# Later transposes, new orders of the first tiles, and rope and norm of 48 K tiles on VectorE in place of GpSimd

## The chip, the cores and the metric

The kernel runs on all 8 cores of one Trainium2 chip (trn2). Each core computes one of the 8 sequences of the batch, from the same weights, and nothing passes between the cores. The metric is the device time of the slowest core in microseconds.

## The reference

One pre-norm transformer layer on x of 8 x 2048 x 2048 (float32): attention with a compressed key and value path, then a feed-forward of width 8192 with a quantised gelu. Cut to what matters:

```python
def layernorm(x): return (x - mean(x)) / sqrt(var(x) + 1e-5)
def rmsnorm(x, w): return x * rsqrt(mean(x * x) + 1e-6) * w        # over the 128 of a head

# attention: 16 heads of 128, S = 2048
x_ = layernorm(x)
q = rmsnorm((x_ @ wq).reshape(b, s, 16, 128), q_norm_w)
latent = x_ @ w_kv_down                                            # 2048 -> 512
v = latent @ wv
q = concat([rope(q[..., :64]), q[..., 64:]])
k = rmsnorm(concat([rope(latent @ w_k_rope), latent @ w_k_nope]), k_norm_w)
attn = softmax(causal(q @ k.T / sqrt(128)))
x = x + (attn @ v) @ wo

# feed-forward
h = layernorm(x) @ W1.T
a = gelu(clip(round(h / 0.1), -32768, 32767) * 0.1)
x = x + a @ W2.T
```

## The kernel before

**Tiles and stages.** A token tile is 128 tokens; 16 of them (numbered t or c) make the sequence. Heads are taken in four groups of four. A Q tile or K tile is the projection of one token tile for one head group (128 x 512, one PSUM bank), a V tile likewise; a latent tile (kind L) is the 512 latent columns of a token tile. All projections stand in the list PROJ with a kind, a head group, a tile and the slot in which they end, and BANK gives each its PSUM bank.

The program runs through slots. Slots -15 to -1 are the front: slot -15 holds latent tiles 0 to 3 and Q tiles 0 to 3 of group 0, whose weights arrive in quarters (d_kv, d_q0); each of slots -14 to -3 holds one latent tile, one Q tile, one or two K tiles and one V tile of group 0, and slots -2 and -1 the rest. Slots 0 to 293 are attention: slot n issues one group of four score tiles (128 keys by 256 queries), the exp of that group on ScalarE, and two slots later the product with V. Into these slots plan() puts the projections of groups 1 to 3, a quarter of a Q tile or a whole K or V tile at a time, because the keys and values of a group may be overwritten only as the group before is done with them: K and V tiles come close together at slots 52 to 75, 123 to 147 and 194 to 219, Q tiles between these. Slots from 236 on hold the first output projections. Behind attention come the other output projections, the second layernorm and the feed-forward.

**The life of a Q or K tile** (number m in the list NT). TensorE projects it. ScalarE's evac() squares it into sqf (one buffer) and copies it into tok (four buffers, m % 4). VectorE's reduce_rope() sums the squares (s_sq), adds eps (s_red) and, if ON_DVE[m], applies rope: four operations on rt1 and rt2. GpSimd's root() takes the power -1/2 (s_rs). The norm, two multiplies on tok, is VectorE's norm() if ON_DVE[m]; otherwise GpSimd runs key_rope(), root() and key_norm() for it, with gt1 and gt2. TensorE's trans() transposes tok into bank 7, the only bank for that, and VectorE's t_out() writes it to kT or qT with the head weight. Every transpose waits until the one before has been evacuated (s_TE).

**The order around the change is written out for every engine.** RED gives the slot in which VectorE reduces (and GpSimd roots) tile m: the one behind its projection. NORM gives the slot of VectorE's norm, two behind. TSLOT gives the slot of the transpose: three behind for a Q tile, four for a K tile, special for the front. TSEQ sorts these transposes with those of the attention outputs (kind "o") and T_AT lists them by slot. FIRST_S and LAST_S hold the first and last slot in which a group's K tile is used. Each engine walks through the slots in program order; none runs ahead of a wait:

- SyncE's sync_prog() loads x tiles; tile 5 waits for d_q0[1], tile 6 for d_q0[3].
- GpSimd's gpsimd_prog() issues the casting weight loads and runs ln_pow (for layernorm), root and the K tiles' work. RED_LATE are the four Q tiles of slot -15.
- VectorE's vector_prog() has stats(k), shift(k) and ln_copy(k) of the layernorm of tile k, and, behind stats(6), reduce_rope and norm of the four RED_LATE tiles, with one ln_copy, one shift and two t_out between them. Its loop over slots -13 to -1 follows, then the loop over attention: av_out, mask, v_copy, norm, t_out, reduce_rope in each slot.
- ScalarE's scalar_prog() has apply(k) and first_half(k) of the layernorm, evac(), and in each attention slot the exp, then evac(). An evac's square waits for the reduce of the tile before it.
- TensorE's tensor_prog() has ln_t(k), the layernorm transposes, and in an attention slot score, then trans and piece in turn, then weigh.

64 Q and 64 K tiles pass through this. In the kernel before, all Q tiles and K tiles 10, 12 and 14 of group 0 are on VectorE, 61 K tiles on GpSimd.

Of the kernel before, what the change touches and what calls it, by code (L numbers as in the profile page):

```python
# [225 lines left out]
ON_DVE = [PROJ[e][0] == "Q" or (PROJ[e][1] == 0 and PROJ[e][2] in (10, 12, 14)) for e in NT]  # L226
# [6 lines left out]
for _m, _e in enumerate(NT):  # L233
    _k, _g, _t, _s = PROJ[_e]
    if _s == -15:
        RED_LATE.append(_m)
        TSLOT[_m] = -14 if _t < 2 else -13
        continue
    RED.setdefault(_s + 1, []).append(_m)
    if _s < 0:  # L240
        TSLOT[_m] = {13: -2, 14: -1, 15: 1}.get(_t, _s + 1) if _k == "K" else _s + 1
    else:
        NORM.setdefault(_s + 2 if ON_DVE[_m] else _s + 1, []).append(_m)
        TSLOT[_m] = _s + (3 if _k == "Q" else 4)

# [90 lines left out]
def build_nc():  # L336
# [111 lines left out]
    with contextlib.ExitStack() as stk:  # L448
# [81 lines left out]
        def sync_prog(sy):  # L530
# [12 lines left out]
            for c in range(4, 16):  # L543
                if c == 4:
                    sy.wait_ge(d_kv[3], 16)
                if c == 5:
                    sy.wait_ge(d_q0[1], 16)
                if c == 6:
                    sy.wait_ge(d_q0[3], 16)
                sy.wait_ge(s_ln, XPREV[c] + 1)  # L550
                load_x(c)
# [55 lines left out]
        def gpsimd_prog(g):  # L607
# [41 lines left out]
            def key_rope(m):  # L649
                b = tok[m % 4]  # L650
                tc = PROJ[NT[m]][2]
                xv = view(b, 0, [[128, 4], [16, 2], [1, 16]])
                g.wait_ge(s_tk, m + 1)
                if RANK[m] >= 1:
                    g.wait_ge(s_ng, RANK[m])
                g.tensor_tensor(gt1, xv, view(ck, tc * 16, [[0, 4], [0, 2], [1, 16]]), OP.mult)
                g.tensor_tensor(gt2, xv, view(sk, tc * 16, [[0, 4], [0, 2], [1, 16]]), OP.mult
                                ).then_inc(s_g1, 1)
                g.wait_ge(s_g1, RANK[m] + 1)
                g.tensor_tensor(gt1[:, :, 0, :], gt1[:, :, 0, :], gt2[:, :, 1, :], OP.add)  # L660
                g.tensor_tensor(gt1[:, :, 1, :], gt1[:, :, 1, :], gt2[:, :, 0, :], OP.subtract
                                ).then_inc(s_g2, 1)
# [6 lines left out]
            def key_norm(m):  # L669
# [13 lines left out]
            for k in range(4, 7):  # L683
                ln_pow(k)
            for m in RED_LATE:
                root(m)
            for s in range(-14, END):
                c = s - P0
                for m in RED.get(s, []):
                    if not ON_DVE[m]:  # L690
                        key_rope(m)
                    root(m)
                    if not ON_DVE[m]:
                        key_norm(m)
# [47 lines left out]
        def vector_prog(v):  # L742
# [204 lines left out]
            ln_copy(4)  # L947
            stats(6)
            v.wait_ge(s_cst, 3)
            for j in range(4):  # L950
                if j == 2:
                    ln_copy(5)
                    t_out(*T_AT[-14][0])
                if j == 3:
                    shift(6)
                    t_out(*T_AT[-14][1])
                reduce_rope(RED_LATE[j])
                norm(RED_LATE[j])
            stats(7)
            for s in range(-13, 0):  # L960
                c = s - P0
                if c + 2 < 16:
                    shift(c + 2)
                evs = T_AT.get(s, [])
                red = RED.get(s, [])
# [10 lines left out]
                if c + 1 < 16:  # L976
                    ln_copy(c + 1)
                for kind, a, b in evs[:1]:
                    t_out(kind, a, b)
# [7 lines left out]
                for kind, a, b in evs[1:]:  # L987
# [78 lines left out]
        def scalar_prog(s):  # L1066
# [50 lines left out]
            for c in range(4, 18):  # L1117
                for j, e in enumerate(ENDED.get(c + P0, [])):
# [6 lines left out]
            s.wait_ge(s_nb, 1)  # L1125
# [39 lines left out]
        def tensor_prog(t):  # L1165
# [180 lines left out]
            for p in range(4):  # L1346
                if p == 2:
# [185 lines left out]
```

## Time and profile before

| | |
|---|---|
| median of 3 runs | 2834.56 us (2832.78 to 2924.06) |
| profiled execution | 2833.17 us |
| its span on the slowest core (core 2) | 2831.6 us |
| spans of all cores | 2824.2 to 2831.6 us |
| TensorE (PE) busy | 2719.0 us, 96% |
| VectorE (DVE) busy | 952.8 us, 34% |
| ScalarE (ACT) busy | 698.5 us, 25% |
| GpSimd (POOL) busy | 409.6 us, 14% |

Busy times and all rows are those of one profiled execution, on its slowest core, counted from the first instruction. Slots -15 to -1 are about the first 218 us, attention lasts to about 890 us, and the rest is the output projections and the feed-forward. Shares over the whole span say little of the first third, in which the engines share the work; the rows further down take it apart. PEclk is the granted clock of TensorE as a part of full speed: 1.0 is 2.4 GHz and 0.5 is 1.2 GHz.

### The profile page before, as it was taken

The numbers are of one execution on the slowest core, as the hardware profiler recorded it, in microseconds if no ns is written. First come the engines' busy times: TensorE is split into PE (matmuls) and PEld (weight loads), VectorE is DVE, ScalarE is ACT, GpSimd is POOL, SyncE is SP. The second block draws the span as 40 slices with busy tenths as digits, with TensorE's granted clock in tenths as the row PEclk, the third lists the DMA queues.
The fourth block names the chain that finished last, engine by engine and source line by source line (L and its number), as shares of the span: only waits on it lengthen the run. The fifth ranks groups of instructions, "written<-read, shape, count | busy, mean of one in ns | idle before, by whom it ended". The sixth has DMA issues, their size and how long they took to land.

```text
span 2831.6 us, 45836 instructions; the slowest of 8 cores (2824.2 to 2831.6 us)
## 1 busy us (share of the span) xinstructions
PE 2719.0 (96%) x16095; PEld 1417.9 (50%) x16384; DVE 952.8 (34%) x2217; ACT 698.5 (25%) x885; POOL 409.6 (14%) x711
## 2 busy tenths in 40 slices
PE   6889999898899999999999999999999999999999
PEld 4656656565665444444444444444444444444444
DVE  4765665656545543330002331001332001332000
ACT  3546656566653112110001110000111000111000
POOL 1455564735400000000000000000000000000000
PEclk9999999999999999999999999999999999999999
DMA  9138976876986729975655445655445665445562
GB/s 225 61 76 112 106 105 98 113 113 105 151 161 160 214 111 238 227 199 179 185 180 170 150 151 184 196 184 170 150 155 165 200 187 177 150 155 165 182 197 89
DMA packets 114619, 445.63 MB, mean 157 GB/s; under 512 B 13792, under 2 KB 20192, under 8 KB 106208
## 3 DMA queue, kind: packets, MB, share of 16 engines
q1 hardware_dynamic: 90432, 335.72, 38.0%
q0 software_dynamic: 14752, 90.19, 22.5%
q10 hardware_dynamic: 9216, 16.78, 1.8%
q8 instruction: 141, 2.31, 0.3%
q14 instruction: 78, 0.64, 0.1%
HBM read 499.25 MB, written 100.66 MB: 212 GB/s over the span
## 4 chain that ended last, share of the span: by engine, by line
PE 88%; POOL 3%; issue 3%; DVE 2%; DMA 2%; DVEq 1%; ACT 1%; POOLq 0%; SPq 0%; ACTq 0%
PE b L1461 16%; PE sp L1461 16%; PE b L1433 16%; PE sp L1433 16%; PE b L1204 6%; PE sp L1413 5%; PE b L1328 3%; PE sp L1299 3%; PE b L1241 2%; POOL rs L667 2%; DMA wqa<-wqp 1%; PE b L1231 1%; PE b L1256 1%; DVEq L821 1%; PE b L1225 1%
## 5 line engine op out<-in xcount | busy, mean ns | idle before, releaser
L1145 ACT ACTIVATE act<-t 128x512 bf16<-128x512 f32 x256 | 161.1, 629 | 1382.2 <-DVE t L1046 1382.2
L1461 PE MATMUL b<-wr,act 128*128 128x512 bf16 x2008 | 441.2, 379 | 2.1
L1461 PE MATMUL sp<-wr,act 128*128 128x512 bf16 x2008 | 441.2, 379 | 2.1
L1433 PE MATMUL sp<-ln2T,wr 128*128 128x512 bf16 x2006 | 440.3, 379 | 2.2
L1433 PE MATMUL b<-ln2T,wr 128*128 128x512 bf16 x2006 | 440.1, 379 | 2.2
L1132 ACT ACTIVATE pt<-sp,nb 128x1024 bf16<-128x1024 f32 (+2 forms) x288 | 306.6, 1068 | 223.6 <-PE sp L1299 205.1
L1461 PEld LDWEIGHTS b<-wr,act 128*128 128x128 bf16 x2048 | 200.4, 98 | 241.6
L1461 PEld LDWEIGHTS sp<-wr,act 128*128 128x128 bf16 x2048 | 200.4, 98 | 241.6
L1433 PEld LDWEIGHTS b<-ln2T,wr 128*128 128x128 bf16 x2048 | 200.4, 98 | 241.6
L1433 PEld LDWEIGHTS sp<-ln2T,wr 128*128 128x128 bf16 x2048 | 200.3, 98 | 241.4
L1328 PE MATMUL b<-vt,pt 128*128 128x129 bf16 x2176 | 174.0, 221 | 12.1 <-DVE avt L896 11.0
L1328 PEld LDWEIGHTS b<-vt,pt 128*128 128x128 bf16 x2176 | 146.9, 98 | 76.7 <-issue 19.2
L1041 DVE TENSOR_SCALAR t<-b 128x512 f32<-128x512 f32 x128 | 88.5, 692 | 278.3 <-PE b L1433 278.3
L1041 DVE TENSOR_SCALAR t<-sp 128x512 f32<-128x512 f32 x128 | 88.5, 692 | 275.7 <-PE sp L1433 275.7
L667 POOL TENSOR_TENSOR rs<-se,half 128x4 f32<-128x4 f32 x128 | 140.2, 1095 | 253.2 <-DVE se L822 253.2
L1063 DVE TENSOR_TENSOR xr<-sp,xr 128x512 f32<-128x512 f32 x32 | 22.1, 692 | 418.9 <-PE sp L1461 418.9
L1063 DVE TENSOR_TENSOR xr<-b,xr 128x512 f32<-128x512 f32 x32 | 22.1, 692 | 418.8 <-PE b L1461 418.8
L1204 PE MATMUL b<-wqa,lb 128*128 128x512 bf16 x599 | 151.2, 384 | 4.0 <-DVE vt L856 1.8
L1046 DVE TENSOR_SCALAR t<-t 128x512 f32<-128x512 f32 x256 | 109.5, 428 | 42.9 <-issue 42.7
L1299 PE MATMUL sp<-qT,kT 128*128 128x256 bf16 x768 | 120.2, 274 | 0.0
L820 DVE TENSOR_REDUCE ss<-sqf 128x4 f32<-128x512 f32 x128 | 86.7, 678 | 18.7 <-ACT sqf L1093 18.4
L1413 PE MATMUL sp<-lb,qT 128*128 128x512 bf16 x385 | 89.3, 379 | 0.6
(154 smaller groups left out, 2241.7 us busy)
## 6 DMA issues: line engine op xcount, KB each, us to landing
wr<-w1b SPq DMA_DIRECT2D x256, 512.0 KB, 4.0
wr<-w2b SPq DMA_DIRECT2D x256, 512.0 KB, 4.3
w1b<-w1p POOLq DMA_DIRECT2D x64, 512.0 KB, 11.7
w2b<-w2p POOLq DMA_DIRECT2D x64, 512.0 KB, 9.2
xa<-x SPq DMA_DIRECT2D x16, 1024.0 KB, 8.4
xd<-x SPq DMA_DIRECT2D x16, 1024.0 KB, 7.6
x2s<-xd SPq DMA_DIRECT2D x16, 1024.0 KB, 5.1
xr<-x2s SPq DMA_DIRECT2D x64, 256.0 KB, 4.7
```

The source lines that it names most:

```text
L667: g.tensor_tensor(rs[m % 4], se[m % 4], half, OP.pow).then_inc(s_rs, 1)
L820: v.tensor_reduce(ss[m % 4], sqf, axis=AX, op=OP.add).then_inc(s_sq, 1)
L1041: v.tensor_scalar(t1[k % 2], bank[4 * (tb % 2) + fc % 4], M32, -M32, OP.add, OP.add).then_inc(s_f1a, 1)
L1046: v.tensor_scalar(t2[k % 2], t1[k % 2], 32767.0, -32768.0, OP.min, OP.max).then_inc(s_f1b, 1)
L1132: s.activation(pt[n % 3][:, lo:hi], pair[n % 2][:, lo:hi], AF.Exp, bias=nb, scale=ROOT_DK).then_inc(s_exp, 1)
L1145: s.activation(act[:, fc, :], t2[fc % 2], AF.Gelu_apprx_tanh, scale=0.1).then_inc(s_gel, 1)
L1204: return t.matmul(bank[BANK[e]], lb[:, tc, dc, :], (wqb if g == 1 else wqa)[:, dc, :], start=(dc == 0), stop=(dc == 15))
L1299: mm = t.matmul(o[:, p * 256:p * 256 + 256], key, q_block(4 * g + hh, 2 * qq, 2), start=True, stop=True)
L1328: mm = t.matmul(bank[4][:, qc * 129:qc * 129 + 129], pt[n % 3][:, at:at + 128], vt[:, kt, hh, :], start=(first and qc == qcs[0]), stop=(fi ...
L1413: mm = t.matmul(bank[wi % 4], q_block(h, c, 1), wo_of(dq, h), start=(h == 0), stop=(h == 15))
L1433: mm = t.matmul(bank[4 * (tb % 2) + fc % 4], wt[:, dc * 128:(dc + 1) * 128], ln2T[:, dc, (3 - tb) * 512:(4 - tb) * 512], start=(dc == 0), ...
L1461: return t.matmul(bank[b0 + tcl], act[:, fc, tcl * 128:(tcl + 1) * 128], wt[:, fs * 512:(fs + 1) * 512], start=(fc == 0), stop=(fc == 63))
```

## The change

It has seven parts.

1. ON_DVE: all K tiles of groups 1 to 3 (48 of them) go from GpSimd to VectorE; Q tiles 1 and 3 of group 0 go from VectorE to GpSimd, whose key_rope and key_norm become pool_rope and pool_norm and take Q tiles too.
2. TSLOT: K tiles 13 and 14 of group 0 are transposed one slot later (-1 and 0 in place of -2 and -1). A tile of groups 1 to 3 is transposed a slot later where the tile that uses its tok buffer next is projected two slots or more behind the old place, and a K tile is first used two slots or more behind it. That holds for all 48 Q and 45 of the 48 K tiles.
3. SyncE: x tile 6 is loaded when the third quarter of wqa has landed, not the fourth.
4. GpSimd: ln_pow(6) and ln_pow(7) are mixed in with the four RED_LATE tiles.
5. VectorE: the first two RED_LATE tiles stand ahead of stats(6), and what follows up to slot -13 is in a new order.
6. ScalarE: a small exp on posh, which nobody reads afterwards, stands in slot -2; it brings the exp table load there, ahead of the first exp of attention.
7. TensorE: ln_t(4) stands ahead of the fourth quarter of the Q pass, not the third.

```diff
@@ -223,7 +223,8 @@
 V_LATE = [e for e in range(len(PROJ)) if PROJ[e][0] == "V" and PROJ[e][3] >= 0]
 VIDX = {e: i for i, e in enumerate(V_EARLY)}
 VIDX.update({e: i for i, e in enumerate(V_LATE)})
-ON_DVE = [PROJ[e][0] == "Q" or (PROJ[e][1] == 0 and PROJ[e][2] in (10, 12, 14)) for e in NT]
+ON_DVE = [(PROJ[e][0] == "Q" and not (PROJ[e][1] == 0 and PROJ[e][2] in (1, 3))) or
+          (PROJ[e][0] == "K" and (PROJ[e][1] > 0 or PROJ[e][2] in (10, 12, 14))) for e in NT]
 RANK = []
 _c = {True: 0, False: 0}
 for _m in range(len(NT)):
@@ -238,10 +239,13 @@
         continue
     RED.setdefault(_s + 1, []).append(_m)
     if _s < 0:
-        TSLOT[_m] = {13: -2, 14: -1, 15: 1}.get(_t, _s + 1) if _k == "K" else _s + 1
+        TSLOT[_m] = {13: -1, 14: 0, 15: 1}.get(_t, _s + 1) if _k == "K" else _s + 1
     else:
         NORM.setdefault(_s + 2 if ON_DVE[_m] else _s + 1, []).append(_m)
         TSLOT[_m] = _s + (3 if _k == "Q" else 4)
+        _next = PROJ[NT[_m + 4]][3] if _m + 4 < len(NT) else NSLOT
+        if _next >= TSLOT[_m] + 2 and (_k == "Q" or FIRST_S[_g, _t] >= TSLOT[_m] + 2):
+            TSLOT[_m] += 1
 
 
 W_END = {i: PROJ[EIDX["W", 3, 4 * i + 3]][3] for i in range(NWT // 4)}
@@ -546,7 +550,7 @@
                 if c == 5:
                     sy.wait_ge(d_q0[1], 16)
                 if c == 6:
-                    sy.wait_ge(d_q0[3], 16)
+                    sy.wait_ge(d_q0[2], 16)
                 sy.wait_ge(s_ln, XPREV[c] + 1)
                 load_x(c)
 
@@ -646,16 +650,21 @@
             ln_pow(3)
             g.memset(vt[:, :, :, 128:129], 1.0).then_inc(s_cst, 1)
 
-            def key_rope(m):
+            def pool_rope(m):
                 b = tok[m % 4]
-                tc = PROJ[NT[m]][2]
+                kind, q, tc, slot = PROJ[NT[m]]
                 xv = view(b, 0, [[128, 4], [16, 2], [1, 16]])
+                if kind == "Q":
+                    ct = view(cq, tc * 32, [[0, 4], [16, 2], [1, 16]])
+                    st = view(sq, tc * 32, [[0, 4], [16, 2], [1, 16]])
+                else:
+                    ct = view(ck, tc * 16, [[0, 4], [0, 2], [1, 16]])
+                    st = view(sk, tc * 16, [[0, 4], [0, 2], [1, 16]])
                 g.wait_ge(s_tk, m + 1)
                 if RANK[m] >= 1:
                     g.wait_ge(s_ng, RANK[m])
-                g.tensor_tensor(gt1, xv, view(ck, tc * 16, [[0, 4], [0, 2], [1, 16]]), OP.mult)
-                g.tensor_tensor(gt2, xv, view(sk, tc * 16, [[0, 4], [0, 2], [1, 16]]), OP.mult
-                                ).then_inc(s_g1, 1)
+                g.tensor_tensor(gt1, xv, ct, OP.mult)
+                g.tensor_tensor(gt2, xv, st, OP.mult).then_inc(s_g1, 1)
                 g.wait_ge(s_g1, RANK[m] + 1)
                 g.tensor_tensor(gt1[:, :, 0, :], gt1[:, :, 0, :], gt2[:, :, 1, :], OP.add)
                 g.tensor_tensor(gt1[:, :, 1, :], gt1[:, :, 1, :], gt2[:, :, 0, :], OP.subtract
@@ -666,7 +675,7 @@
                 g.wait_ge(s_red, m + 1)
                 g.tensor_tensor(rs[m % 4], se[m % 4], half, OP.pow).then_inc(s_rs, 1)
 
-            def key_norm(m):
+            def pool_norm(m):
                 b = tok[m % 4]
                 g.wait_ge(s_rs, m + 1)
                 g.wait_ge(s_g2, RANK[m] + 1)
@@ -680,18 +689,25 @@
             g.memset(qwc[0:32, :], 1.0).then_inc(s_cst, 1)
             g.wait_ge(s_bnd, 1)
             g.tensor_tensor(brt, bnd, posh, OP.pow).then_inc(s_brt, 1)
-            for k in range(4, 7):
-                ln_pow(k)
-            for m in RED_LATE:
+            ln_pow(4)
+            ln_pow(5)
+            for j, m in enumerate(RED_LATE):
+                if not ON_DVE[m]:
+                    pool_rope(m)
                 root(m)
-            for s in range(-14, END):
+                if not ON_DVE[m]:
+                    pool_norm(m)
+                if j == 1:
+                    ln_pow(6)
+            ln_pow(7)
+            for s in range(-13, END):
                 c = s - P0
                 for m in RED.get(s, []):
                     if not ON_DVE[m]:
-                        key_rope(m)
+                        pool_rope(m)
                     root(m)
                     if not ON_DVE[m]:
-                        key_norm(m)
+                        pool_norm(m)
                 if 0 <= c + 3 < 16:
                     ln_pow(c + 3)
                 if s == -4:
@@ -945,23 +961,34 @@
             stats(5)
             shift(5)
             ln_copy(4)
+            v.wait_ge(s_cst, 3)
+
+            def early(j):
+                reduce_rope(RED_LATE[j])
+                if ON_DVE[RED_LATE[j]]:
+                    norm(RED_LATE[j])
+
+            early(0)
+            early(1)
+            ln_copy(5)
+            t_out(*T_AT[-14][0])
             stats(6)
-            v.wait_ge(s_cst, 3)
-            for j in range(4):
-                if j == 2:
-                    ln_copy(5)
-                    t_out(*T_AT[-14][0])
-                if j == 3:
-                    shift(6)
-                    t_out(*T_AT[-14][1])
-                reduce_rope(RED_LATE[j])
-                norm(RED_LATE[j])
+            early(2)
+            t_out(*T_AT[-14][1])
+            shift(6)
+            early(3)
+            ln_copy(6)
+            t_out(*T_AT[-13][0])
             stats(7)
+            t_out(*T_AT[-13][1])
+            shift(7)
             for s in range(-13, 0):
                 c = s - P0
-                if c + 2 < 16:
+                if 7 < c + 2 < 16:
                     shift(c + 2)
                 evs = T_AT.get(s, [])
+                if s == -13:
+                    evs = evs[2:]
                 red = RED.get(s, [])
                 late = c + 3 >= 16
                 for m in red[:1]:
@@ -973,10 +1000,11 @@
                         reduce_rope(m)
                         if ON_DVE[m]:
                             norm(m)
-                if c + 1 < 16:
+                if 6 < c + 1 < 16:
                     ln_copy(c + 1)
-                for kind, a, b in evs[:1]:
-                    t_out(kind, a, b)
+                if s > -13:
+                    for kind, a, b in evs[:1]:
+                        t_out(kind, a, b)
                 if late:
                     for m in red[1:]:
                         reduce_rope(m)
@@ -984,7 +1012,7 @@
                             norm(m)
                 else:
                     stats(c + 3)
-                for kind, a, b in evs[1:]:
+                for kind, a, b in evs[(0 if s == -13 else 1):]:
                     t_out(kind, a, b)
 
             for n in range(0, END):
@@ -1115,6 +1143,9 @@
             for e in ENDED[-15][4:]:
                 evac(e)
             for c in range(4, 18):
+                if c == 16:
+                    s.wait_ge(s_nb, 1)
+                    s.activation(posh, posh, AF.Exp)
                 for j, e in enumerate(ENDED.get(c + P0, [])):
                     evac(e)
                     if j == 0 and c + 1 < 16:
@@ -1122,7 +1153,6 @@
                         if c + 2 < 16:
                             apply(c + 2)
 
-            s.wait_ge(s_nb, 1)
             for n in range(0, END):
                 if n < NSLOT:
                     lo, hi = exp_span(n)
@@ -1344,7 +1374,7 @@
                     if p == 3:
                         mm.then_inc(s_pj, 1)
             for p in range(4):
-                if p == 2:
+                if p == 3:
                     ln_t(4)
                 t.wait_ge(d_q0[p], 16)
                 for c in range(4):
```

## Rows read from the trace of the kernel before

**Rows 1.** Busy time by stretch (us busy, instructions), granted clock, DMA share, GB/s.

```profile
core 2: us, PE busy (x) PEld busy (x) DVE busy (x) ACT busy (x) POOL busy (x), PEclk, DMA share, GB/s
62.00:100.00 38.00, 28.58 (x290) 20.18 (x291) 28.45 (x80) 15.23 (x22) 13.72 (x20) 0.87 0.38 126
170.00:224.00 54.00, 43.19 (x356) 25.54 (x358) 29.44 (x74) 23.93 (x37) 29.03 (x47) 0.94 0.35 56
224.00:338.00 114.00, 108.03 (x940) 71.49 (x955) 66.34 (x205) 73.93 (x93) 52.89 (x80) 1.00 1.02 121
338.00:402.00 64.00, 56.15 (x480) 36.26 (x486) 46.86 (x124) 37.14 (x49) 44.67 (x83) 0.97 0.67 98
512.00:576.00 64.00, 52.59 (x449) 34.19 (x455) 42.88 (x111) 34.40 (x45) 43.98 (x84) 0.95 0.98 119
686.00:754.00 68.00, 54.95 (x486) 36.56 (x493) 45.58 (x121) 38.06 (x48) 49.58 (x91) 0.97 0.99 140
```

**Rows 2.** Chain of waits in the front: start us, us, what.

```profile
15.92 38.60 DMA wqa<-wqp
54.63 7.85 DMA xa<-x
...
65.71 0.69 DVE ss L820
```

**Rows 3.** Timeline of the front: start us, us, instruction, [idle before, releaser].

```profile
54.56 0.61 PE L1171 MATMUL sp<-ident,lna 128*128 128x128 bf16 x8 [1.72 <-ACT lna L1075]
...
60.10 0.58 ACT L1093 ACTIVATE sqf<-b 128x512 f32<-128x512 f32 x1
...
68.12 0.29 DVE L845 TENSOR_TENSOR tok<-rt,rs 128x128 bf16<-128x128 f32 x1 [0.60 <-POOL rs L667]
...
76.38 3.73 PE L1197 MATMUL b<-lb,wkv 128*128 128x128 bf16 x64 [0.95 <-ACT lb L1102]
...
89.51 0.58 PE L1256 MATMUL b<-ident,tok 128*128 128x128 bf16 x4 [4.83 <-DVE qT L868]
...
95.47 5.10 PE L1197 MATMUL sp<-lb,wkv 128*128 128x128 bf16 x64
```

**Rows 4.** Timeline of the passage into attention.

```profile
213.82 0.59 PE L1256 MATMUL b<-ident,tok 128*128 128x128 bf16 x4 [3.28 <-POOL tok L675]
...
219.66 1.28 ACT L1132 ACT_TABLE_LOAD   x1
```

**Rows 5.** TensorE's waits, 170 to 224 us: us in total, times, longest.

```profile
PE b L1256 <- POOL tok L675: 6.3, 4, 3.3
...
PE b L1256 <- DVE tok L847: 1.4, 1, 1.4
```

**Rows 6.** TensorE's waits, 150 to 900 us.

```profile
PE b L1256 <- POOL tok L675: 14.4, 13, 3.3
...
PE b L1256 <- DVE tok L847: 7.8, 11, 1.4
...
PE b L1256 <- DVE qT L877: 2.6, 6, 0.9
```

**Rows 7.** Chain of waits, 690 to 712 us: GpSimd's K tiles.

```profile
696.45 0.43 POOL gt L656
...
700.66 0.43 POOL gt L656
```

**Rows 8.** Timeline of VectorE around a Q tile's rope and norm.

```profile
340.42 0.29 DVE L834 TENSOR_TENSOR rt<-tok,cq 128x128 f32<-128x128 bf16 x1
...
341.27 0.29 DVE L905 TENSOR_TENSOR pt<-pt,tri 128x256 bf16<-128x256 bf16 x1
...
342.25 0.51 DVE L845 TENSOR_TENSOR tok<-rt,rs 128x128 bf16<-128x128 f32 x1
...
343.15 0.67 DVE L820 TENSOR_REDUCE ss<-sqf 128x4 f32<-128x512 f32 x1
```

**Rows 9.** VectorE by line and shape, 338 to 402 us: busy us, mean ns.

```profile
L905 DVE TENSOR_TENSOR pt<-pt,tri 128x256 bf16<-128x256 bf16 x17 | 6.3, 381 | 0.2
```

**Rows 10.** Line L905, 224 to 754 us: ns least/median/greatest.

```profile
L905 DVE TENSOR_TENSOR pt<-pt,tri x98: 277/292/923, 227.7 to 753.8; 128x256 bf16<-128x256 bf16 x98
```

## The prediction

> **What bounds the kernel now.** I read the busy time by stretch first [rows 1]. TensorE has the most busy time in every stretch and sets the end; the stretches with little of it are the front (28.6 of 38 us, at a granted clock of 0.87), the passage into attention (43.2 of 54 us at 0.94) and the three stretches in which the K and V tiles of the next head group are made back to back (56.2 of 64, 52.6 of 64, 55.0 of 68). I call these three dense; each of the three long stretches between them, where Q tiles are made, is like the third row (108.0 of 114). Behind 860 us nothing that the change touches runs. What can be won is therefore idle time of TensorE ahead of 760 us, and clock: a mean of 0.87 over 38 us is 4.9 us of full speed lost, and with 0.94, 0.97, 0.95 and 0.97 in the four others the sum is about 15 us.
>
> Next come the chain of waits and the timeline at the front [rows 2, 3]. The chain runs through the landing of the last quarter of wqa (15.92 + 38.60 = 54.5 us), then the load of x tile 6 (to 62.5), then the first reduce of a Q tile at 65.71. That reduce needed only ACT's square, which ended at 60.68: it stood behind stats(6) in VectorE's order, and stats(6) behind a transfer that waited for d_q0[3]. TensorE then idles 4.83 us at 89.51 behind a late evacuation, and works at half clock (1.2 in place of 2.4 GHz) behind it. In the passage [rows 4, 5] one transpose, that of K tile 13, waits 3.28 us for GpSimd, and the half clock follows it too. Last, who waited for whom in attention [rows 6].
>
> **The change part by part, front.** ln_t(4) goes behind the third quarter of the Q pass: the 1.72 us that TensorE idles ahead of it [rows 3] are filled by a quarter that had landed, so the Q pass ends at about 60.7 instead of 62.4. VectorE may reduce Q tile 0 at 60.75 instead of 65.71. From there I followed the new order by hand with durations of this stretch (a tile on VectorE 3.1 us from reduce to reduce, its norm begun 2.4 us behind its reduce, as 65.71 and 68.12 show). Tiles 0 and 1 are done by 64.0 and 67.5, the latter on GpSimd. stats(6) now stands behind them, at 66.6 to 69.7; the reduce of tile 2 comes at 69.7, and ACT's evacuations of tile 3 and of the latent tile 4 let first_half(5) end at 73.1. TensorE starts latent tile 5 at 73.2 instead of 76.38. But then stats(7), the evacuation of Q tile 3 and shift(7) stand ahead of the reduce of Q tile 4, which I get at 83.4 against 83.88: TensorE waits about 4.0 us for that tile's norm, and about 3.2 us more for K tile 0, whose transpose needs the evacuation behind stats(8), at 91.5. Latent tile 6 starts at 91.9 instead of 95.47. So 3.6 us are won, and I take 0.4 more for a shorter overlap of the half clock with it: 4 us. Lower bound 1.5 (the half clock, which followed idle time of 4.83 us here, covers all of tile 6), upper 7 (it doesn't come). x tile 6 asked for at d_q0[2] is hidden: it is wanted at 66.6 and landed at 62.5 already. It shares the engines with the last quarter of wqa for the last microsecond; that quarter is wanted at 57.2, 2.7 us later than it landed. Q tiles 1 and 3 on GpSimd cost VectorE nothing and lie beside its other work.
>
> **Into attention.** K tiles 13 and 14 are transposed a slot later: V tiles 13 and 14 fill the 3.28 us, of which I see 0.9 left. K tile 14 then waits about 1.9 us for the evacuation of K tile 13, which VectorE reaches only behind the reduce of K tile 15. The table load of 1.28 us [rows 4] leaves the path to the first exp, as ACT is idle at that point of the last projections. By hand the second score group is issued 1.9 us and the third 1.5 us earlier; with some of the half clock gone I take 2 us, from 0.5 (the wait only moves) to 4 (all of the wait and half of the clock's 3.2 us).
>
> **Transposes one slot later.** Of 96 tiles that are transposed within attention 93 shift by a slot, about 2.4 us in the dense stretches. The transposes wait 7.8 us for VectorE's norm, of which 1.4 are the passage's, and 2.6 us for an evacuation [rows 5, 6]: 9.0 us, each wait under 1.5 us, so a slot covers them. Against that, slots with two or three transposes in them stay as many (23 in place of 25, three of them with three transposes), so waits on the one transposing bank go on. A tok buffer is held a slot longer, but the rule shifts only where the next user ends two slots or more behind. I take 6.5 us, from 3 to 9.
>
> **K tiles of groups 1 to 3 on VectorE.** 48 tiles move. GpSimd takes 4.21 us from one such tile to the next when they queue (696.45 to 700.66) [rows 7], and slots are shorter than that where three K tiles follow each other: there TensorE waited for GpSimd. Over the three dense stretches that is 8.1 us, the 14.4 us of [rows 6] less the 6.3 us of [rows 5]. Gone are these, and of a tile's work only root stays on GpSimd. What comes on VectorE: rope 340.42 to 341.27, 0.85 us, and norm 342.25 to 343.15, 0.90 us, of which 0.2 is GpSimd's interference (its first multiply took 0.51 there and 0.29 at 68.12 [rows 3]), so 1.55 us a tile [rows 8]. Ten tiles in the first dense stretch are 15.5 us on an engine that is busy 46.9 of 64. GpSimd's vector work goes, though, and VectorE's own gets shorter: the mask took 381 ns in this stretch against a least of 277, 17 x 0.104 = 1.8 us [rows 9, 10]. So VectorE needs 60.6 of 64 us, in the second stretch 42.9 + 15.5 - 1.8 = 56.6 of 64, in the third, with eleven tiles, 45.6 + 17.0 - 1.8 = 60.8 of 68: 95, 88 and 89%. At this load in a strict order, its evacuations, masks and av outputs come later, and those are what TensorE waits for in these stretches besides. So I give back half of the 8.1: 4 us gained, from 12 gained (all 8.1 and their clock) to 12 lost (below). In the Q stretches six tiles more are 9 us on 66 of 114 and are hidden.
>
> A rule bears on this. The mask of 277 to 923 ns [rows 10] shows that VectorE is held up at times. The Trainium skill (SBUF — State Buffer, "SBUF: two separate sides") says that an operation of VectorE with two SBUF inputs and one of GpSimd that reads SBUF exclude each other for the whole instruction. [...] The same rule would explain the relief of 1.8 us.
>
> **Sum.** 4 + 2 + 6.5 + 4 = 16.5 us. The profiled execution took 2833.2 us (its span 2831.6), 1.4 us less than the median of the runs, 2834.6. I start half way between the two: 2833.9 - 16.5 = 2817.4 us.
>
> **Rivals.** *VectorE becomes the bound, and the kernel is slower.* Its place is the dense stretches: three K tiles in three consecutive slots ask for about 4.3 us of VectorE each with a slot at 2.4, the reduce comes late, ACT's square waits for it, and the next exp stands behind the square. Price: without the relief, and with 0.9 + 0.85 + 0.1 = 1.85 us a tile, VectorE needs 65.4, 61.4 and 66.0 us. With 0.5 to 1 us of a held exp for each of the 31 tiles the three stretches get 15 to 30 us longer than they are with no gain. It decides from the point where they lose more than the 12.5 us won elsewhere, a good 4 us each; I put it at 20 lost: 2841 us. For it: the share of 95%, and TensorE waiting for ACT's tok already. Against: GpSimd's 4.21 us a tile was longer than VectorE's whole extra. Chance 0.10.
> *The waits only change their name.* The later transposes meet VectorE as late as before, and front and passage give 4: in all 8 us won, 2826 us. For it: more work on the engine that they wait for. Against: it has over 40 us spare in each Q stretch. Chance 0.20.
> *The clock comes back too.* The shorter waits no longer bring half clock in the front, the passage and the dense stretches: of 15 us some 9 return, and 2 more of the waits: 2806 us. For it: each fall of the clock came at or just behind idle time (4.83, 3.28 us). Against: I see 4.0 and 3.2 us left in the front. Chance 0.15.
>
> **How the numbers follow.** The forecast (0.55) has its own range of 2811 to 2823. To hold 8 in 10 the range takes in nearly all of the second rival and the near half of the third: 2808 to 2831. A measurement of this kernel tells about 2% from no change, 57 us; no case reaches that: faster 0.01, same 0.98, slower 0.01.
>
> **What would show it.** Front: the first reduce of a Q tile at 61 us, latent tiles 5 and 6 near 73 and 92 us. Passage: first exp with no table load before it, no wait of 3 us. Q stretches: waits of the transposes for norm under 2 us in all. Dense stretches: no wait for GpSimd's tok, VectorE at 88 to 95%, each stretch 0 to 3 us shorter. It is wrong if a dense stretch is longer than before, if ACT's square waits for reduces there, or if the front's idle times add up to what they were.

## The result, and the profile after

The changed kernel is slower: ratio 1.0105, 95% interval 1.009 to 1.012, which is 30 us; the medians of the comparison were 2865.7 us after and 2834.3 us before. The forecast of 2817.4 us and its range of 2808 to 2831 are missed, and so are the times of all three rivals (2841, 2826 and 2806 us), though the first of them had the direction right. A 1% loss counts as "no change" by the bound of 2%.

The page of the changed kernel, its slowest core (the profiled execution took 2866.8 us):

```profile
span 2865.3 us, 45791 instructions; the slowest of 8 cores (2851.9 to 2865.3 us)
...
PE 2731.6 (95%) x16095; PEld 1424.7 (50%) x16384; DVE 1003.9 (35%) x2493; ACT 697.8 (24%) x886; POOL 291.4 (10%) x435
```

VectorE is busy for 35% of the span, so nothing here looks like a bound; the loss is in a few stretches. To find them I took from each trace the start of the exponential (the instruction of ScalarE that opens each slot) on all eight cores, and their median. Differences to the kernel before, us; the last row is what the changed kernel gains (minus) or loses (plus) from the slot of the column before to this one:

```
slot              0     2    50    75   123   147   193   225   287
before, us    220.1 222.5 331.3 398.2 509.4 572.0 677.9 754.9 881.7
changed        -3.2  -1.0  -0.9 +12.0 +10.5 +19.3 +19.0 +29.3 +29.5
within                     +0.1 +12.9  -1.5  +8.8  -0.3 +10.3  +0.2
```

Slots 50 to 75, 123 to 147 and 193 to 225 are the dense stretches, where K and V tiles of the next head group come back to back. They lose 12.9 + 8.8 + 10.3 = 32.0 us, which is the whole result. The other stretches of attention together give back 1.5 us, and of the front's 3.2 us only 1 is left two slots later.

The rows that answer to [rows 1] (busy us by stretch; the last three lie about where the dense stretches now are, though not to the slot), core 0:

```profile
core 0: us, PE busy (x) PEld busy (x) DVE busy (x) ACT busy (x) POOL busy (x), PEclk, DMA share, GB/s
62.00:100.00 38.00, 28.04 (x262) 20.89 (x262) 26.45 (x69) 16.56 (x25) 19.16 (x32) 0.82 0.35 123
170.00:224.00 54.00, 43.69 (x365) 25.67 (x367) 29.41 (x74) 24.14 (x39) 29.60 (x48) 0.97 0.36 58
224.00:338.00 114.00, 106.94 (x931) 72.23 (x947) 71.25 (x235) 72.51 (x91) 35.26 (x43) 0.99 1.03 123
337.00:410.00 73.00, 57.30 (x447) 35.84 (x454) 56.20 (x180) 35.02 (x46) 19.70 (x23) 0.88 0.55 88
520.00:592.00 72.00, 58.12 (x461) 35.59 (x467) 56.60 (x181) 36.12 (x46) 21.70 (x26) 0.91 0.92 118
697.00:780.00 83.00, 63.49 (x519) 40.30 (x526) 64.63 (x207) 43.06 (x55) 25.73 (x29) 0.94 0.91 129
```

Fixed windows hold other slots in each kernel, so the dense stretches are better compared by their slots. For slots 50 to 75, 123 to 147 and 193 to 225 I took the median of the eight cores each, and added the three up. "Full speed lost" is the length times the share by which the granted clock was below full:

```
                           before   changed
length, us                  206.2     238.1
VectorE busy, us            140.3     178.0
VectorE busy, share           68%       75%
TensorE busy, us            176.1     187.5
full speed lost, us           6.0      15.3
```

Read three things. VectorE's work grew by 38 us, a little less than the 43 that the forecast added (178.0 us for 135.4 in its own windows), and since the stretches grew as well, it is busy for only 75% of them. TensorE does the same matmuls in more time: 20 of the 32 us are idle time of TensorE, and 11 are matmuls that take longer. And its clock fell: in the windows it is 0.88, 0.91 and 0.94, where [rows 1] have 0.97, 0.95 and 0.97, and by the slots 9 us more of full speed are lost. On core 0 it fell three times in the first dense stretch (at 352.6, 376.5 and 396.9 us), each time at or just behind idle time of TensorE of 2.93, 1.91 and 2.29 us, so I take the clock as a part of the loss and not as a cause of its own.

What TensorE waited for in attention (224 to 830 us: us in total, times, longest), changed kernel:

```profile
PE b L1358 <- DVE avt L912: 28.2, 34, 2.8
PE b L1291 <- DVE kT L888: 11.9, 10, 2.3
PE b L1291 <- DVE qT L884: 5.4, 3, 2.9
PE b L1286 <- DVE qT L893: 4.8, 5, 1.3
```

and the kernel before in the same window:

```profile
PE b L1328 <- DVE avt L896: 8.7, 13, 1.4
PE b L1256 <- POOL tok L675: 8.0, 9, 2.0
```

The waits for GpSimd's tok, 8.1 us in the dense stretches before [rows 5, 6], are gone, as are those for VectorE's norm. In their place TensorE waits for VectorE's *outputs*: for avt (the normalised attention output, which frees the one bank that the next unit needs) 28.2 us, where the kernel before had 8.7, and for the evacuations of transposes 22.1 us. ACT's square, the route that my first rival named, waits for VectorE's reduces hardly more than before (10.8 us between 224 and 830 us, 9.5 before).

The timeline shows how this comes about, at one place. VectorE in the first dense stretch (start us, us, instruction, [idle before]):

```profile
391.82 0.29 DVE L850 TENSOR_TENSOR rt<-tok,ck 128x128 f32<-128x128 bf16 x1
...
392.67 0.16 DVE L908 RECIPROCAL rl<-b 128x2 f32<-128x2 f32 x1
392.90 0.42 DVE L912 TENSOR_TENSOR avt<-b,rl 128x256 bf16<-128x256 f32 x1
393.25 0.48 DVE L921 TENSOR_TENSOR pt<-pt,tri 128x256 bf16<-128x256 bf16 x2
393.82 0.29 DVE L861 TENSOR_TENSOR tok<-rt,rs 128x128 bf16<-128x128 f32 x1
394.03 0.55 DVE L863 TENSOR_TENSOR tok<-tok,rs 128x384 bf16<-128x384 bf16 x1
394.50 0.48 DVE L888 TENSOR_SCALAR kT<-b,kwc 128x512 bf16<-128x512 bf16 x1
395.72 0.42 DVE L893 COPY qT<-b 128x512 bf16<-128x512 bf16 x1 [0.74 <-PE b L1291]
...
402.35 0.17 DVE L908 RECIPROCAL rl<-b 128x2 f32<-128x2 f32 x1 [1.30 <-PE b L1358]
```

And TensorE beside it:

```profile
391.92 1.03 PE L1261 MATMUL b<-wv,latT 128*128 128x512 bf16 x4
395.23 0.38 PE L1291 MATMUL b<-ident,avt 128*128 128x128 bf16 x4 [2.29 <-DVE kT L888]
```

From 385.9 us, where the view behind these rows begins, to 394.98, the end of the kT evacuation, VectorE has no idle time that the profile reports. TensorE's transposes of the output need the transposing bank, which is free when the kT evacuation begun at 394.50 has ended; in front of that stand the rope of one K tile (391.82 to 392.67, 0.85 us) and the norm of another (393.82 to 394.50, 0.68 us). TensorE idles 2.29 us, and then VectorE waits for TensorE in its turn: 0.74 us at 395.72, 1.30 at 402.35. So a ring forms: VectorE is late in bursts, TensorE stops, and what TensorE did not do is what VectorE then waits for. This is how a VectorE that is busy for 75% of these stretches can hold TensorE up.

The front, which answers to [rows 3]: VectorE's first Q reduce, the first exponential with its table load ahead of it in ScalarE's order, and TensorE's two late starts.

```profile
62.94 0.69 DVE L836 TENSOR_REDUCE ss<-sqf 128x4 f32<-128x512 f32 x1 [2.20 <-ACT sqf L1121]
```

```profile
214.20 1.28 ACT L1148 ACT_TABLE_LOAD   x1
...
218.47 1.16 ACT L1162 ACTIVATE pt<-sp,nb 128x1024 bf16<-128x1024 f32 x1
220.71 1.11 ACT L1162 ACTIVATE pt<-sp,nb 128x1024 bf16<-128x1024 f32 x1 [1.08 <-PE sp L1329]
```

```profile
74.80 5.36 PE L1227 MATMUL b<-lb,wkv 128*128 128x128 bf16 x64 [2.43 <-ACT lb L1130]
...
90.02 0.59 PE L1286 MATMUL b<-ident,tok 128*128 128x128 bf16 x4 [4.20 <-DVE tok L863]
...
94.47 0.58 PE L1286 MATMUL b<-ident,tok 128*128 128x128 bf16 x4 [2.15 <-DVE qT L884]
94.85 3.40 PE L1227 MATMUL sp<-lb,wkv 128*128 128x128 bf16 x30
```

Latent tile 5 starts at 74.80 us in place of 76.38, but with 64 matmuls in 5.36 us in place of 3.73: the half clock now falls on it too. Tile 6 starts at 94.85 in place of 95.47. In the passage the 3.28 us wait is gone. The first exponential comes early, but the second has to wait for its scores.

### The profile page after: what moved, and what is told of

Its sections match the earlier page's. It is cut to its first block, busy times and chain, and to the rows that moved or that the text cites. A ratio compares the mean times of both kernels' runs of the same rounds, so it can differ in the third digit from the quotient of the medians.

```text
span 2865.3 us, 45791 instructions; the slowest of 8 cores (2851.9 to 2865.3 us)
## 1 busy us (share of the span) xinstructions
PE 2731.6 (95%) x16095; PEld 1424.7 (50%) x16384; DVE 1003.9 (35%) x2493; ACT 697.8 (24%) x886; POOL 291.4 (10%) x435
## 4 chain that ended last, share of the span: by engine, by line
PE 86%; DVE 4%; issue 3%; DVEq 3%; POOL 2%; DMA 2%; ACT 1%; POOLq 0%; ACTq 0%; SPq 0%
PE b L1491 15%; PE sp L1491 15%; PE sp L1463 15%; PE b L1463 15%; PE b L1234 5%; PE sp L1443 5%; PE b L1358 3%; PE sp L1329 3%; PE b L1271 2%; DVEq L837 1%; POOL rs L676 1%; DMA wqa<-wqp 1%; PE b L1227 1%; PE b L1255 1%; PE b L1286 1%
## 5 line engine op out<-in xcount | busy, mean ns | idle before, releaser
L676 POOL TENSOR_TENSOR rs<-se,half 128x4 f32<-128x4 f32 x128 | 146.0, 1141 | 428.2 <-DVE se L838 428.2
L1091 DVE TENSOR_TENSOR xr<-sp,xr 128x512 f32<-128x512 f32 x32 | 22.1, 692 | 418.8 <-PE sp L1491 418.8
L1234 PEld LDWEIGHTS b<-wqa,lb 128*128 128x128 bf16 x640 | 61.1, 99 | 60.3 <-issue 8.9
```

Of the source, the lines that this page charges most:

```text
L676: g.tensor_tensor(rs[m % 4], se[m % 4], half, OP.pow).then_inc(s_rs, 1)
L1234: return t.matmul(bank[BANK[e]], lb[:, tc, dc, :], (wqb if g == 1 else wqa)[:, dc, :], start=(dc == 0), stop=(dc == 15))
```

## The experiments

Theory V: the K tiles' work on VectorE costs the time, as it stands ahead of outputs and evacuations. Theory L: the later transposes cost it. A ratio is always to the kernel before, timed on the same chip; 0.001 is 2.8 us. Where two ratios from different chips are subtracted, this assumes that a change costs the same on each, and by the intervals such a difference is good to 7 to 9 us at best.

**All K tiles of groups 1 to 3 back on GpSimd**, the rest of the change kept:

```
-          (PROJ[e][0] == "K" and (PROJ[e][1] > 0 or PROJ[e][2] in (10, 12, 14))) for e in NT]
+          (PROJ[e][0] == "K" and PROJ[e][1] == 0 and PROJ[e][2] in (10, 12, 14)) for e in NT]
```

> The changed kernel with one part taken back: the 48 K tiles of groups 1 to 3 are on GpSimd again. Theory V (VectorE's load): the changed kernel loses its time in the three stretches of slots 52 to 75, 123 to 147 and 194 to 219, by 13, 9 and 10 us on the median core, because VectorE cannot serve 31 more K tiles there; without them those stretches go back to their old length or under it and the kernel takes 2820 to 2834 us. Theory L (the later transposes): the collisions on the one transposing bank cost the time, three transposes in slots 74, 146 and 218; then most of it stays and this kernel takes 2850 to 2862 us.

Ratio 0.9956 (0.9931 to 0.9982): 0.0149 less than the change, 42 us (by the intervals 34 to 51). TensorE's waits (224 to 830 us):

```profile
PE b L1358 <- DVE avt L912: 13.1, 18, 2.2
PE b L1291 <- DVE kT L888: 5.1, 6, 1.4
```

**The kernel before with only those K tiles on VectorE** (the same condition, the other way round):

> The kernel before with one part of the change alone: K tiles of groups 1 to 3 on VectorE. Theory V: slower by 20 to 35 us, 2855 to 2870 us. Theory L: about as before or a little faster, 2826 to 2838 us, as GpSimd's 8 us of waits in the dense stretches are gone.

Ratio 1.0153 (1.0116 to 1.0191), 43 us slower than before, more than the 20 to 35 expected, with about the same waits as the change:

```profile
PE b L1328 <- DVE avt L896: 25.8, 31, 2.4
PE b L1261 <- DVE kT L872: 14.5, 11, 2.3
```

**The kernel before with only the later transposes:**

```
         TSLOT[_m] = _s + (3 if _k == "Q" else 4)
+        _next = PROJ[NT[_m + 4]][3] if _m + 4 < len(NT) else NSLOT
+        if _next >= TSLOT[_m] + 2 and (_k == "Q" or FIRST_S[_g, _t] >= TSLOT[_m] + 2):
+            TSLOT[_m] += 1
```

> The kernel before with one part of the change alone: the transposes of 93 tiles in attention one slot later. Theory V: faster by 3 to 12 us, 2822 to 2831 us, as the transposes' waits for norm (17 us in all with GpSimd's) are covered. Theory L: slower by 10 us or more, 2845 to 2860 us.

Ratio 0.9955 (0.9937 to 0.9973), 13 us faster, interval 8 to 18.

**The changed kernel without them** (the three lines taken out):

> The changed kernel without the later transposes in attention. Theory V: still slow, 2858 to 2872 us, and the waits of the transposes for VectorE's norm come on top. Theory L: 2828 to 2838 us. A third outcome, 2845 to 2855 us, would say that the two parts cost only together: VectorE late, and slots with two or three transposes to be late for.

Ratio 1.0157 (1.01 to 1.0215), 15 us above the changed kernel by the two ratios, whose intervals overlap; at slot 225 of the profiled executions it is 18 us behind it. Theory L falls: both ways round the later transposes help. The K tiles alone make the loss.

**Where do K tiles cost it?** The condition for K tiles of groups 1 to 3 is now the place of their projection: on VectorE outside the dense stretches (17 tiles) in the first kernel, inside (31) in the second.

```
+DENSE = [(50, 76), (122, 148), (192, 221)]
-          (PROJ[e][0] == "K" and (PROJ[e][1] > 0 or PROJ[e][2] in (10, 12, 14))) for e in NT]
+          (PROJ[e][0] == "K" and (PROJ[e][1] > 0 and not any(a <= PROJ[e][3] < b for a, b in DENSE) or
+                                  PROJ[e][1] == 0 and PROJ[e][2] in (10, 12, 14))) for e in NT]
```

> The changed kernel with the K tiles of groups 1 to 3 split by place: the 17 that are projected outside the three dense stretches stay on VectorE, the 31 inside them (projection slots 50-75, 122-147, 192-220) go back to GpSimd. Theory V1 (the price is paid only where VectorE's list is packed, in the dense stretches, and there nearly all of it): within 5 us of the run with all K tiles on GpSimd, 2823 to 2830 us, ratio 0.996 to 0.999; slots 52-75, 123-147 and 194-220 as long as in that run. Theory V2 (each K tile on VectorE costs about the same, some 0.85 us, wherever it is): 17/48 of 42 us more, 2838 us, ratio 1.002.

Ratio 0.9989 (0.9972 to 1.0005): 0.0033 above the first run, 9 us, between the two forecasts. The intervals of the two overlap, and by the exponentials of the profiled executions they are 1.7 us apart at slot 225 (9.3 and 11.0 us ahead of the kernel before).

> The mirror of the run before: the 31 K tiles of the dense stretches on VectorE, the 17 others on GpSimd, else the changed kernel. Theory V1: 2860 to 2868 us, as the changed kernel, ratio 1.009 to 1.012. Theory V2: 31/48 of 42 us above the 2824 with all on GpSimd, 2851 us, ratio 1.006. If the two halves do not add up to the whole (their sum clearly below 42 us), the loss needs more than load in one stretch.

Ratio 1.009 (1.0074 to 1.0106): 0.0134 above the first run, 38 us, 1.2 us a tile. By the exponentials it is the dense stretches again: ahead of before by 1.7 us at slot 50, behind by 8.8 at slot 75, by 13.9 at 147 and by 23.5 at 225. The parts give 9 + 38 = 47 us for the 42 of the whole, the same within the intervals. So four fifths of the loss or more belong to the 31 dense tiles, and that the 17 others cost anything is not shown.

**Load or wait?** All K tiles on GpSimd, and VectorE does work of the same shapes for nobody (its outputs are scratch):

```
+            def dummy_rope():
+                xv = view(tri, 0, [[0, 4], [16, 2], [1, 16]])
...
+            def dummy_norm():
...
                 for m in RED.get(n, []):
                     reduce_rope(m)
+                    if not ON_DVE[m] and PROJ[NT[m]][1] > 0:
+                        dummy_rope()
```

(dummy_norm() in the next slot, at the place where the change puts the norm.)

> All 48 K tiles on GpSimd as in the first run, but for each VectorE also does work of the same shapes as the rope and the norm (two products 128x128, two sums 128x64, a product 128x128 and one 128x384, with the same drains, at the places where the change puts them), on tables and scratch; nothing waits for it and it waits for nothing. Theory load (what costs is only that these instructions stand in VectorE's strict order ahead of the outputs and evacuations for which TensorE waits): at least 80% of the 42 us, 2858 to 2868 us, with TensorE's waits for avt near 25 to 30 us. Theory waits (the norm's wait for GpSimd's root, and K tiles that are ready later, cost it): 2824 to 2838 us, waits for avt near 13 us. It can also come out above the changed kernel by up to 10 us, since GpSimd still works at the same time and shares access with VectorE: the mask near 380 ns in place of 283.

Ratio 1.0174 (1.0158 to 1.019): 0.0218 above the first run, 62 us. That is 20 us more than the change costs, where up to 10 more were expected. TensorE's waits:

```profile
PE b L1381 <- DVE avt L930: 36.9, 36, 2.6
PE b L1314 <- DVE kT L906: 16.3, 10, 3.0
```

Work that nobody waits for brings back the same waits at the same places. What the change costs therefore needs neither the norm's wait for GpSimd's root nor K tiles that are ready later. That it overshoots is seen in VectorE's rows, 337 to 410 us (busy us, mean ns):

```profile
L890 DVE CAST vt<-b 128x512 bf16<-128x512 f32 x13 | 8.9, 686 | 1.0 <-PE b L1381 0.7 <-PE b L1284 0.3
...
L882 DVE TENSOR_TENSOR dm<-tri,kwc 128x384 bf16<-128x384 bf16 x10 | 7.8, 780 | 0.0
...
L939 DVE TENSOR_TENSOR pt<-pt,tri 128x256 bf16<-128x256 bf16 x16 | 5.4, 348 | 0.0
```

In the changed kernel the mask took 283 ns (below), and here, where GpSimd works on the K tiles at the same time, 348. The product of this size took 552 there and 780 here, but on other operands. By the slots of the dense stretches VectorE has 194.2 us of work here and 178.0 in the changed kernel. So this run shows that load is enough; it does not give its price to the microsecond.

**Order.** The changed kernel, with the norm behind the evacuations in each slot:

```
-                for m in NORM.get(n, []):
-                    if ON_DVE[m]:
-                        norm(m)
                 for kind, x, y in T_AT.get(n, []):
                     t_out(kind, x, y)
+                for m in NORM.get(n, []):
+                    if ON_DVE[m]:
+                        norm(m)
```

> The changed kernel with one block moved in VectorE's order of a slot: the norm of a tile stands behind the evacuations of the transposes in place of ahead of them. Load is the same to the instruction. Theory order (TensorE waits for an evacuation that stands behind 0.7 us of norm): the waits of TensorE for kT and qT (22 us over the run) shrink to half or less and the time falls by 5 to 12 us, 2854 to 2861 us, ratio 1.007 to 1.0095. Theory saturation (VectorE is simply behind in bursts, and what moves ahead of one wait moves behind the next): within 3 us of the changed kernel, 2863 to 2869 us, the waits only pass from kT and qT to avt and tok.

Ratio 1.0095 (1.0074 to 1.0117), 3 us below the changed kernel; by this interval it may be anything from 9 us faster to 3 slower. The waits do move:

```profile
PE b L1358 <- DVE avt L912: 33.5, 35, 2.5
PE b L1291 <- DVE kT L888: 6.4, 8, 1.4
PE b L1234 <- DVE vt L872: 5.5, 2, 3.0
...
PE b L1291 <- DVE qT L884: 2.1, 1, 2.1
```

The evacuations' waits fall from 23.8 us (the 22.1 above and 1.7) to 10.8 (the two rows here and two of 1.6 and 0.7), and those for avt and the V copies rise, 28.2 to 33.5 and 2.6 to 5.9. That is what "saturation" forecast, what is moved ahead of one wait is moved behind the next, but not in full: together these waits fall from 54.6 to 50.2 us, the evacuations' fall by half as the theory of the order had it, and the profiled execution is 8 us ahead of the changed kernel at slot 225, of which 1.7 were there at slot 0. A gain of a few us by the order is not excluded; most of the loss stays, so the order of norm and evacuations does not explain it.

**Front and passage alone**, on the kernel before (the changed kernel less the later transposes and the K tiles of groups 1 to 3 on VectorE):

> The kernel before with the front (the order of the first tiles, transposes 13 and 14, the wait for the chunk, Q tiles 1 and 3 on GpSimd) and the passage (the early exponential) alone: attention transposes as before, all K tiles of groups 1 to 3 on GpSimd. Theory as predicted (front 4 and passage 2 us are kept to the end): 2828 to 2830 us, ratio 0.998. Theory absorbed (the first exp starts 4 us earlier, but by slot 50 nothing is left, as the difference between the first and the third run suggests): 0.999 to 1.001, the first exp earlier by 3 to 4.5 us, slot 2 by 2, slot 225 by less than 1.5.

Ratio 0.9997 (0.9984 to 1.0009): 1 us, and nothing is shown. The exponential of slot 0 starts 4.3 us earlier, that of slot 2 2.1, of slot 50 0.6, of slot 225 0.7. The gain is there at the first exponential and is used up within attention, as the expectation "absorbed" had it.

**The opposite dose**: all K tiles on GpSimd, and the 48 copies of V tiles moved from VectorE to ScalarE, behind the exponential of the same slot (the added lines are ScalarE's):

```
-                    if PROJ[e][0] == "V" and PROJ[e][3] >= 0:
-                        v_copy(e)
+                for e in ENDED.get(n - 1, []):
+                    if PROJ[e][0] == "V" and PROJ[e][3] >= 0:
+                        v_copy(s, e)
```

> The changed kernel with all K tiles of groups 1 to 3 back on GpSimd, and besides the 48 copies of V tiles (685 ns each on VectorE, 33 us, nearly all in the dense stretches) moved to ScalarE, where the same copy took 606 ns in the front. The opposite dose to the change: if VectorE's strict order is what TensorE waits for, taking 33 us of it away should gain where adding 75 us lost 42: TensorE's waits for avt from 13 to under 8 us, time 5 to 15 us below that kernel, 2809 to 2819 us, ratio 0.991 to 0.995. If VectorE is past the bend there already (with K on GpSimd it no longer limits), 0 to 3 us; if ScalarE's exponentials come late behind the copies (29 us more on an engine busy 45 of 73 us), slower than that kernel by 2 to 10 us, with TensorE's waits for pt or tok grown.

Ratio 0.9975 (0.9964 to 0.9987), no gain over the kernel it was made from, rather 4 us more. Its rows:

```profile
PE b L1359 <- DVE avt L904: 11.8, 18, 1.3
...
PE b L1262 <- ACT vt L1183: 4.9, 8, 1.0
PE b L1292 <- DVE kT L880: 4.8, 7, 1.2
...
PE b L1235 <- ACT vt L1183: 2.3, 4, 0.7
```

Taking 0.685 x 48 = 33 us from VectorE leaves the waits for avt where they were (11.8 us, 13.1 in the first run) and adds 7.2 us for ScalarE's copies, which may hide a small gain. With K tiles on GpSimd there is no sign that VectorE's load limits; its price is not a straight line.

> The first run's kernel again, on the chip of the two others, in more rounds: it is what both are compared with. 2822 to 2827 us, ratio 0.994 to 0.997.

Ratio 0.9961 (0.9948 to 0.9974), as the first time (0.9956). This is the kernel to keep, with the later transposes alone (0.9955) equal to it within the intervals: some 11 us faster than before.

VectorE's load in the dense stretches (slots 50 to 75, 123 to 147 and 193 to 225, sums of the medians of the cores), and the time:

```
                                 length   VectorE busy   share of length   ratio
V copies on ScalarE             201.4 us      116.4 us         58%         0.9975
K tiles on GpSimd               199.8         141.4            71%         0.9956
K tiles on GpSimd, again        200.9         141.4            70%         0.9961
the change                      238.1         178.0            75%         1.0105
K tiles on GpSimd, dummy work   248.5         194.2            78%         1.0174
```

The front, the passage and the later transposes are in all of them. The share of the length hides how full VectorE is, because the stretches grow with the load. Set against the 200 us that the same slots take undisturbed, the loads are 58%, 71%, 89% and 97%. Between 58% and 71% nothing is lost; from 71% to 89% 42 us are lost, and at 97% 62. Where between 71% and 89% the bend lies was not tried (no run had half of the dense K tiles), and neither were the front and the passage apart from each other.

## Why the prediction was wrong

- **K tiles on VectorE: the step that failed.** Its inputs held. A tile's rope and norm on VectorE cost 0.85 + 0.68 = 1.53 us for the 1.55 forecast, the dense stretches asked 178.0 us of VectorE (the same figure as forecast, though by the slots the kernel before had 140.3 and not 135.4, so less was added), and the waits for GpSimd's tok went. What failed is "so I give back half of the 8.1: 4 us gained", with bounds of 12 either way. Measured: 42 us lost, far outside these bounds. I compared VectorE's need with the length of a stretch and took a need just below it as nearly free. But VectorE and TensorE hand work to each other several times in a slot through single buffers (one bank for outputs, one for transposes), so each must be *idle in time*, not on average. And the 8.1 us of GpSimd's waits were bought with 31 x 1.53 = 47 us of work on the engine of which TensorE waits for every output; that comparison alone should have warned me. The 8.1 us were counted twice besides: with the later transposes alone, on the kernel before, the waits for GpSimd's tok between 224 and 830 us are 1.8 us in place of 8.0, and with all K tiles on GpSimd in the changed kernel 2.0. About 2 us were left for the move to save.
- **The rival "VectorE becomes the bound"** had the right place and sign, and I gave it 0.10. Its size was 20 us for 42, its path (reduce, ACT's square, exp) was not the one: the square's waits grew by 1 us only. The path was avt and the evacuations. Its argument "GpSimd's 4.21 us a tile was longer than VectorE's whole extra" compared an engine that TensorE rarely waited for with one that it always waits for.
- **Later transposes: 6.5 us forecast, 3 to 9 as bounds.** Measured 13 (8 to 18) on the kernel before, 10 with the front beside it (0.9997 to 0.9961), and 15 between the two kernels with K on VectorE. Direction right, size probably low: the lower ends of these intervals reach the upper bound of 9. At the exponentials the first of these is 10.3 us ahead at slot 225, of which 1.4 + 2.3 + 2.3 = 6.0 in the dense stretches. I counted only the waits that name norm and evacuation, and not those for GpSimd's tok, 6.2 us, which the slot covers as well.
- **Front and passage: 4 + 2 us forecast, 1 measured** (2.5 lost to 4.5 gained). Latent tile 5 came 1.6 us earlier for the 3.2 forecast and tile 6 0.6 for 3.6. The first reduce came at 62.94 and not at 61, as ACT's square was late (it ended at 62.84 in place of 60.68, behind the layernorm's apply). The two waits came out as I had them in kind (4.20 and 2.15 us for 4.0 and 3.2), and "a shorter overlap of the half clock" was wrong: it covers tile 5 too. And a gain before the first exponential did not last: 4.3 us at slot 0 were 2.1 at slot 2 and 0.6 at slot 50. What uses it up was not taken apart.
- **The clock** did not come back, it went: 9 us more of full speed lost in the dense stretches, by the medians of the cores.
- **The sum** by the measured terms: 1 + 10 - 42 = 31 us lost, against the 30 found. This is no independent check, as the 42 were taken from the changed kernel itself; the 43 lost by the K tiles alone on the kernel before are one.

## What to carry to other kernels

Before work is moved onto an engine, compare the time that it adds there with the time that the other engines wait for the old owner: 47 us of work was moved to save 8 us of waits. In a tightly coupled pipeline with single buffers and a fixed order, an engine is full before it is busy all the time; here work for 71% of a stretch cost nothing and work for 89% cost 42 us. The busy share measured afterwards does not tell this, as the stretch grows with the load: it read 75%. For the same reason compare equal slots and not equal windows of time. Measure the load alone, with work that nobody waits for: one run then says whether order and waits matter at all.

## What the runs showed of the hardware

The time of the same VectorE instruction goes with what GpSimd does beside it. The mask and the copy of V in the changed kernel, 337 to 410 us, where GpSimd is busy 19.7 of 73 us:

```profile
L872 DVE CAST vt<-b 128x512 bf16<-128x512 f32 x14 | 9.6, 688 | 1.0 <-PE b L1358 0.7 <-PE b L1261 0.3
...
L863 DVE TENSOR_TENSOR tok<-tok,rs 128x384 bf16<-128x384 bf16 x12 | 6.6, 552 | 0.0
L921 DVE TENSOR_TENSOR pt<-pt,tri 128x256 bf16<-128x256 bf16 x17 | 4.6, 283 | 0.1
```

and in the kernel before, where it is busy 47.3:

```profile
L856 DVE CAST vt<-b 128x512 bf16<-128x512 f32 x16 | 11.0, 685 | 2.4 <-PE b L1328 2.3
...
L905 DVE TENSOR_TENSOR pt<-pt,tri 128x256 bf16<-128x256 bf16 x18 | 6.6, 376 | 0.4 <-ACT pt L1132 0.2
```

The mask, with two inputs in SBUF, went from 376 to 283 ns; the copy, with one input in PSUM, stayed (685, 688, and 686 in the run with dummy work). The relief that the forecast counted was real: 17 x 0.093 = 1.6 us, in a stretch that grew by 13.

The Trainium skill (SBUF — State Buffer, "SBUF: two separate sides") says that a VectorE operation with two SBUF inputs and a GpSimd one that reads SBUF lock each other out of a shared pair of ports. These rows agree with it: the mask went from 376 to 283 ns with less work on GpSimd, and the copy, which reads PSUM, stayed at 685 and 688.
